# K, V and K's variances computed inside the state scan, with variance rows in four partition groups

## The edit

K's four tiles, the variance rows of K, and V's four tiles become nine tasks. TensorE does one in each of the scan states 2 to 10, in the bank that the spread of C uses, and ScalarE copies the result out two states later; the spread of C then comes behind the state's sum. The products that nobody reads go. Each variance row is kept in four groups of 32 partitions, one for each 128 tokens, so root and reciprocal act on 128 x 128 elements, and 16 products spread the rows of four tiles at once. K is scaled while LN3 runs, the factors of the head normalisation move from VectorE to ScalarE, and eight products that nobody reads (DENSE) stand ahead of the spreading of Q's rows. The diff, cut to its core:

```diff
@@ -63,12 +63,13 @@
 HALF = 2
-FILLERS = 4
 DCA_TURN = 2
 RG = 32
 B_AT, C_AT = DR, RG + DR
 JOIN_AT = (15, 23)
-K_THEN_Q = [4, 5, 6, 7, 0, 1, 2, 3]
+FIRST_TASK = 2
+TASKS = 2 * LT + 1
+DENSE = 8
...
+    sq, sqk = arena[:, 7], arena[:, 0]
+    Vn = arena[:, 0]
+    Pr = [arena[:, (1, 6)[s // 2], 2 * (s % 2):2 * (s % 2) + 2] for s in range(4)]
     PT = arena[:, 7:10].rearrange("p a (s q) l -> p (a s) q l", s=2)
...
@@ -597,6 +601,24 @@
                     act.wait_ge(conv_ready.sem, conv_ready.at(b, first + e + 1))
                     act.activation(U[:, e], conv[:, e], ACT.Silu, bias=vec("conv_b", e)).then_inc(u_ready.sem, 1)
                 load_table(ACT.Exp)
+            def keep_task(b, i):
+                if not 0 <= i < TASKS:
+                    return
+                act.wait_ge(kv_ready.sem, kv_ready.at(b, i + 1))
+                if i < KT:
+                    act.activation(K[i][:, 0:MAIN], ps[:, 5, 0:MAIN], ACT.Identity, bias=qkbias[:, KT + i:KT + i + 1])
+                    act.activation(K[i][:, MAIN:L], ps[:, 5, MAIN:L], ACT.Identity,
+                                   bias=qkbias[:, 2 * KT + i:2 * KT + i + 1]).then_inc(kv_sb.sem, 1)
+                    act.wait_ge(kv_sb.sem, kv_sb.at(b, i + 1))
+                    act.activation(sqk[:, i], K[i], ACT.Square).then_inc(sqk_ready.sem, 1)
+                elif i == KT:
+                    act.activation(sdk, ps[:, 5, 0:P], ACT.Copy).then_inc(kv_sb.sem, 1)
+                else:
+                    j = i - KT - 1
+                    n = P if j < LT - 1 else MAIN - 3 * P
+                    act.activation(Vn[0:n, j], ps[0:n, 5, :], ACT.Copy).then_inc(kv_sb.sem, 1)
             mixer_in(0, 0)
             for b in range(B):
@@ -625,6 +647,7 @@
                         i = act.activation(dA[n % 2][:, e, 1:L], delta[:, e, 1:L], ACT.Exp,
                                            scale=negA[:, e * DS + n:e * DS + n + 1])
                     i.then_inc(dA_ready.sem, 1)
+                    keep_task(b, n - 2 - FIRST_TASK)
                     if n < DS - 1:
                         act.wait_ge(c_ready.sem, c_ready.at(b, n + 1))
...
+                act.wait_ge(kv_sb.sem, kv_sb.at(b, KT + 1))
+                act.activation(sdk, sdk, ACT.Sqrt, bias=eps[:, 1:2]).then_inc(std_ready.sem, 1)
                 ln_root(b, 1)
...
-                                       bias=qkbias[:, i + KT:i + KT + 1]).then_inc(qc_ready.sem, 1)
+                def key_scaled(i):
+                    act.wait_ge(rb_used.sem, rb_used.at(b, i + 1))
+                    act.activation(K[i][:, 0:MAIN], K[i][:, 0:MAIN], ACT.Identity, bias=aff[:, 3:4], scale=aff[:, 2:3])
+                    act.activation(K[i][:, MAIN:L], K[i][:, MAIN:L], ACT.Identity, bias=aff[:, 5:6],
+                                   scale=aff[:, 4:5]).then_inc(qk_final.sem, 1)
+                def query_scaled(i):
+                    act.wait_ge(rb_used.sem, rb_used.at(b, KT + i + 1))
+                    act.activation(Q[:, i], Q[:, i], ACT.Identity, bias=aff[:, 1:2],
+                                   scale=aff[:, 0:1]).then_inc(qk_final.sem, 1)
+                for i in range(KT):
+                    key_scaled(i)
+                for i in range(KT):
+                    act.wait_ge(proj_ready.sem, proj_ready.at(b, i + 1))
+                    act.activation(Q[:, i], ps[:, 4 + i, :], ACT.Identity, bias=qkbias[:, i:i + 1]).then_inc(qc_ready.sem, 1)
                 act.wait_ge(var_ready.sem, var_ready.at(b, 1))
-                act.activation(sdr[:, :], ps[0:32, 4, :], ACT.Sqrt, bias=eps[0:32, 1:2]).then_inc(std_ready.sem, 1)
+                act.activation(sdr[:, :], ps[:, 0, 0:P], ACT.Sqrt, bias=eps[:, 1:2]).then_inc(std_ready.sem, 1)
                 load_table(ACT.Exp)
...
                 def exps(it):
...
+                for i in range(KT):
+                    query_scaled(i)
                 exps(0)
                 exps(1)
                 act.wait_ge(sd_used.sem, sd_used.at(b, 1))
...
@@ -830,9 +847,28 @@
                 def spread_c(n):
                     if n >= 1:
                         pe.wait_ge(c_sb.sem, c_sb.at(b, n))
-                        for _ in range(FILLERS):
-                            pe.matmul(ps[:, 5, :], identb[:, :], W3[:, 0, 0, :], start=True, stop=True)
                     spread(n, C_AT, c_ready, 5)
+                def task(i):
+                    if i < KT:
+                        for k in range(KC):
+                            pe.matmul(ps[:, 5, 0:MAIN], Wk[:, k, i * P:(i + 1) * P], ctx[:, k, 0:MAIN], start=(k == 0),
+                                      stop=(k == KC - 1))
+                        for k in range(KC):
+                            m = pe.matmul(ps[:, 5, MAIN:L], Wkd[:, k, i * P:(i + 1) * P], ctx[:, k, MAIN:L],
+                                          start=(k == 0), stop=(k == KC - 1))
+                    elif i == KT:
+                        pe.wait_ge(sqk_ready.sem, sqk_ready.at(b, KT))
+                        for c in range(LT):
+                            for k in range(KT):
+                                m = pe.matmul(ps[32 * c:32 * (c + 1), 5, 0:P], headvar[:, KT + k, :], sqk[:, k, c * P:(c + 1) * P],
+                                              start=(k == 0), stop=(k == KT - 1))
+                    else:
+                        j = i - KT - 1
+                        n = P if j < LT - 1 else MAIN - 3 * P
+                        for k in range(KC):
+                            m = pe.matmul(ps[0:n, 5, :], ctx[:, k, j * P:j * P + n], Wv[:, k, :], start=(k == 0), stop=(k == KC - 1))
+                    m.then_inc(kv_ready.sem, 1)
                 pe.wait_ge(xdr_ready.sem, xdr_ready.at(b, 1))
                 spread_b(0)
@@ -843,7 +879,14 @@
                 for n in range(DS):
                     if n + 3 < DS:
                         spread_b(n + 3)
-                    if n + 2 < DS:
+                    t = n - FIRST_TASK
+                    if t == 0 and b == 0:
+                        pe.wait_ge(centred_ready, len(centred))
+                        pe.wait_ge(loaded, 16 * len(loads))
+                    if 0 <= t < TASKS:
+                        pe.wait_ge(c_sb.sem, c_sb.at(b, n + 2))
+                        task(t)
+                    elif n + 2 < DS:
                         spread_c(n + 2)
                     if n < DS - 1:
                         pe.wait_ge(hc_ready.sem, hc_ready.at(b, n + 1))
@@ -857,6 +900,9 @@
                             i.then_inc(ysum_ready.sem, 1)
                     if n < DS - 1:
                         i.then_inc(hc_used.sem, 1)
+                    if 0 <= t < TASKS:
+                        pe.wait_ge(kv_sb.sem, kv_sb.at(b, t + 1))
+                        spread_c(n + 2)
                 for e in range(KT):
                     pe.wait_ge(yz_ready.sem, yz_ready.at(b, e + 1))
...
@@ -877,84 +923,66 @@
                                           start=(k == 0 and part == 0), stop=(k == KT - 1 and part == 2))
                     i.then_inc(ffn_ready.sem, 1)
...
+                def rows_out(first, bank, row):
+                    for i in range(KT):
+                        for c in range(LT):
+                            rows = slice(32 * c, 32 * (c + 1))
+                            m = pe.matmul(ps[:, bank + c, i * P:(i + 1) * P], headrow[rows, first + i, :], row[rows, :],
+                                          start=True, stop=True)
+                    m.then_inc(rb_ready.sem, 1)
+                pe.wait_ge(rrow_ready.sem, rrow_ready.at(b, 1))
+                rows_out(KT, 0, rk)
                 for t in range(LT):
                     pe.wait_ge(xn_ready.sem, xn_ready.at(b, t + 1))
                     for k in range(KT):
                         i = pe.transpose(ps[:, 4 + t, k * P:(k + 1) * P], xn[:, t, k * P:(k + 1) * P], ident[:, :])
                     i.then_inc(xT_ready.sem, 1)
...
+                def query_variance(i):
+                    pe.wait_ge(sq_ready.sem, sq_ready.at(b, i + 1))
+                    for c in range(LT):
+                        m = pe.matmul(ps[32 * c:32 * (c + 1), 0, 0:P], headvar[:, i, :], sq[:, i, c * P:(c + 1) * P],
+                                      start=(i == 0), stop=(i == KT - 1))
+                    return m
+                def dense(n, bank):
+                    for _ in range(n):
+                        pe.matmul(ps[:, bank, :], identb[:, :], W3[:, 0, 0, :], start=True, stop=True)
                 pe.wait_ge(xT_sb.sem, xT_sb.at(b, LT))
                 for e in range(KT):
                     for k in range(KT):
                         i = pe.matmul(ps[:, 4 + e, :], Wq[:, k, e * P:(e + 1) * P], xnT[:, k], start=(k == 0),
                                       stop=(k == KT - 1))
                     i.then_inc(proj_ready.sem, 1)
...
+                    if e == 0:
+                        pe.wait_ge(rb_used.sem, rb_used.at(b, KT))
                     else:
...
+                        query_variance(e - 1)
```

(96 more changed lines are left out.)

94 lines of the change are left out of this document (7 added, 87 removed).

## What the kernel has to compute

```python
def step(state, xs):                       # the scan: 16 states for each of 512 channels
    d_t, B_t, C_t, u_t = xs
    dA = jnp.exp(d_t[..., None] * A)
    state = state * dA + (d_t * u_t)[..., None] * B_t[:, None, :]
    y_t = jnp.einsum('ben,bn->be', state, C_t)
    return (state, y_t)
...
def _ln(t, w, b):                          # over the 32 elements of one head
    m = jnp.mean(t, axis=-1, keepdims=True)
    v = jnp.var(t, axis=-1, keepdims=True)
    return (t - m) * jax.lax.rsqrt(v + EPS) * w + b
...
y_dca = y[:, -DCA:, :]                     # y: the context, 512 x 256, without x in it
y_main = y[:, :-DCA, :]
kv_dca = (y_dca @ Wkv_dca + bkv_dca).reshape(b, DCA, 2, H, HD)
k_dca = _ln(kv_dca[:, :, 0], kn_dca_w, kn_dca_b)
v_dca = kv_dca[:, :, 1]
q = _ln((x @ Wq + bq).reshape(b, s1, H, HD), qn_w, qn_b)
kv = jnp.concatenate([y_main @ Wk + bk, y_main @ Wv + bv], axis=-1).reshape(b, s2, H, 2 * HD)
k = _ln(kv[..., :HD], kn_w, kn_b)
v = kv[..., HD:]
ctx = _attn(qT, k.transpose(0, 2, 1, 3), v.transpose(0, 2, 1, 3)) + DCA_WEIGHT * ctx_dca
...
x = x + tanh(g_xattn[0]) * scan(ctx_1024, _layernorm(x))
x = x + tanh(g_ffn[0]) * ternary_ffn(_layernorm(x))
x = x + tanh(g_xattn[1]) * attention(_layernorm(x), ctx_1024)     # its _layernorm is LN3
x = x + tanh(g_ffn[1]) * experts(_layernorm(x))
```

## Where the time went without the edit

| what | before |
|---|---|
| time, median of 3 runs | 2447.89 us |
| lowest run | 2440.96 us |
| the profiled execution, its own time | 2440.37 us |
| its span | 2438.6 us |
| mean granted TensorE clock | 0.886 of 2.4 GHz |
| TensorE busy | 1967.3 us (81%) |
| VectorE busy | 1623.8 us (67%) |
| ScalarE busy | 1188.6 us (49%) |
| GpSimd busy | 1127.1 us (46%) |

### Its profile

One profiled execution on the slowest core, in us unless ns is written; L12 is line 12 of the kernel. 1 busy time (PEld: TensorE's weight loads), 2 busy tenths in 40 slices (PEclk: granted clock), 3 DMA queues, 4 the chain that ended last, 5 costly groups with the idle time before them and its releaser, 6 DMA issues.

```text
span 2438.6 us, 34698 instructions
## 1 busy us (share of the span) xinstructions
PE 1967.3 (81%) x9632; PEld 1178.1 (48%) x9632; DVE 1623.8 (67%) x1982; ACT 1188.6 (49%) x2061; POOL 1127.1 (46%) x585
## 2 busy tenths in 40 slices
PE   3878996979996979996979999836588888878884
PEld 1333553334552334552334556303577777767773
DVE  7994567984659974357984556301578777777783
ACT  3442464442544433354433542000578888777783
POOL 5640351630542611351620540770467787776673
PEclk7898797989897989587989898958899999999997
DMA  5000000000000000000000005100577777676646
GB/s 196 0 0 1 9 1 1 0 0 2 8 1 1 0 1 11 1 1 0 0 0 1 1 1 190 31 5 26 134 161 152 156 162 160 145 160 141 133 53 104
DMA packets 52521, 131.34 MB, mean 54 GB/s; under 512 B 11258, under 2 KB 11706, under 8 KB 51270
## 3 DMA queue, kind: packets, MB, share of 16 engines
q0 software_dynamic: 32048, 62.79, 14.7%
q1 hardware_dynamic: 20374, 67.28, 8.2%
HBM read 203.33 MB, written 51.08 MB: 104 GB/s over the span
## 4 chain that ended last, share of the span: by engine, by line
PE 19%; issue 8%; DVE 8%; another core or an unknown queue 5%; SPq 3%; ACT 3%; DVEq 3%; ACTq 2%; DMA 1%; POOL 0%; POOLq 0%
PE ps L1124 6%; ACT wgup L739 2%; DVEq L1621 2%; PE ps L1081 2%; PE ps L985 2%; DVE arena L1326 1%; DVE arena L1329 1%; PE ps L956 1%; PE ps L1092 1%; DVE aTp L1636 1%; ACTq L738 1%; DMA region<-in_w_gu 1%; PE ps L1065 1%; PE ps L1013 1%
## 5 line engine op out<-in xcount | busy, mean ns | idle before, releaser
L518 POOL TENSOR_TENSOR arena<-arena,prob_scale 128x992 f32<-128x992 f32 x128 | 235.0, 1840 | 585.5 <-DVE prob_scale L1452 585.5
L512 POOL TENSOR_TENSOR arena<-arena,Cr 128x2048 f32<-128x2048 f32 (+1 forms) x60 | 263.3, 4388 | 289.2 <-DVE arena L1329 289.2
L550 POOL DMA_INDIRECT out<-region,meta x127 | 294.9, 2322 | 158.8 <-ACT region L771 119.7
L1124 PE MATMUL ps<-wgup,GTp 128*128 128x384 f32 x1524 | 303.6, 348 | 2.0 <-DVE GTp L1612 2.0
L1124 PE MATMUL ps<-wdnp,aTp 96*128 96x512 f32 x762 | 214.3, 417 | 109.8 <-DVE aTp L1636 107.5
L1622 DVE TENSOR_TENSOR wgup<-region,wgup 128x1536 fp32r<-128x1536 f32 x127 | 223.2, 1758 | 118.3 <-issue 92.4
L1124 PEld LDWEIGHTS ps<-wgup,GTp 128*128 128x128 f32 x1524 | 265.2, 192 | 4.1 <-DVE GTp L1612 2.9
L855 PE MATMUL ps<-arena,ident 128*128 128x512 f32 x512 | 247.0, 627 | 15.6 <-POOL arena L512 9.8
L542 POOL DMA_INDIRECT region<-Hd,meta x127 | 195.9, 1542 | 108.8 <-DMA meta<-listd 70.4
L1439 DVE TENSOR_REDUCE nm<-ps 128x2 f32<-128x992 f32 x128 | 151.8, 1189 | 126.1 <-PE ps L956 126.1
L739 ACT ACTIVATE wgup<-region 128x1536 fp32r x127 | 189.4, 1492 | 63.5 <-DMA region<-in_w_gu 34.5
(11 more groups left out here) (274 smaller groups left out, 3482.3 us busy)
## 6 DMA issues: line engine op xcount, KB each, us to landing
region<-in_w_gu SPq DMA_DIRECT2D x127, 768.0 KB
region<-in_w_dn SPq DMA_DIRECT2D x127, 384.0 KB
out<-region SPq DMA_DIRECT2D x1, 4352.0 KB, 14.4
Hd<-arena SPq DMA_DIRECT2D x16, 256.0 KB, 6.4
out<-X SPq DMA_DIRECT2D x16, 256.0 KB
out<-out POOLq DMA_DIRECT2D x1, 4096.0 KB, 22.7
X<-in_x SPq DMA_DIRECT2D x1, 3072.0 KB
ctx<-in_ctxT SPq DMA_DIRECT2D x4, 512.0 KB, 3.8
```

The lines of the kernel that those rows point to most:

```text
L512: pool.tensor_tensor(hs[n % 3][:, :e], hs[n % 3][:, :e], Cr[:, n % 2, :].unsqueeze(1).to_broadcast([P, e, L]), ALU.mult).then_inc(hc_ready ...
L518: pool.tensor_tensor(Pr[:, s, :, 0:MAIN], Pr[:, s, :, 0:MAIN], escale[:, s, :].unsqueeze(2).to_broadcast([P, 2, MAIN]), ALU.mult)\
L550: pool.indirect_dma_start((out, out2)[s % 2], bass.IndirectOffsetOnAxis(meta[:, s, 0:1].bitcast(U32), 0), Yb[:, s % 4], None, compute_op=A ...
L1124: ins = pe.matmul(out, a(pa), w(pw), start=(first and i == 0), stop=(last and i == 2))
```

## A guess before measuring

VectorE was taken to pace the scan, and a serial chain of 51.2 us to set the time behind LN3. 2447.89 less 50 us gives 2398, and allowing for less clock loss 2395 us; range 2362 to 2435 us.

## Measured

New time over old: 0.9606, so faster.

The changed kernel took 2365.73 us (median of 10 runs, 2357.66 to 2374.38), the kernel before 2466.67 us in the runs beside it: ratio 0.9606, 95% interval 0.9569 to 0.9643, about 97 us by the ratio and 101 by the medians.

A forecast was written before the change was run, and what follows sets the result against it.

The forecast's parts named there:

- The chain gains 18 us a batch: Behind LN3, from xn to first maxima: K, V and half the row work leave the serial chain, about 18 us a batch.
- Q and its transposes lose about 3 us to a lower clock: Behind LN3: without K's products TensorE is sparse ahead of Q, and a lower clock costs about 3 us.
- The scan pays 2 us of lag a batch and perhaps 1 of slow steps: In the scan: TensorE's task states outlast VectorE's 6.83 us; lag 2 us a batch, slow clock steps perhaps 1.
- The terms given for it: In a scan state: unused products free 1.04 us; a K task needs 1.83 for its main product and 0.5 beside it.
- The rival: In the scan's first task states: without padding TensorE stays at the lower clock, 25 us a batch, near 2495 us; slower: 0.08.
- The net of 12 to 13 us a batch, 50 in all: Over four batches: the chain's gain less the losses at Q and in the scan, 12 to 13 us each, 50 in all.
- The time: Whole kernel: 2447.89 less 50 gives 2398, with less clock loss 2395 us.

## Afterwards

### Why the prediction was right on the chain, and what it left out

The gain of 101 us in the medians (2466.67 to 2365.73 us) has two causes of about equal size. The first is the shorter chain behind LN3, from LN3's factors to the attention's first exponentials: 76.0 us less in four batches, of which 21.5 are lost again in the stretch behind it. The second is a lower TensorE clock in the attention loop: in some batches of the kernel before it stayed at the lower of its two levels for about 80 us, where 20 to 41 are usual, and such a long stretch costs some 28 us. The kernel before had one in its first profile and two in its second, the changed kernel none in its profile; its 10 runs lie within 17 us, less than one long stretch costs. An estimate of the split: the kernel before with a delay of 1.1 us a batch took 2423.1 us and had no long stretch in its profile; less that delay (4.4 us) it is 2418.7. From 2466.7 to there are 48 us for the long stretches, from there to 2365.7 are 53 for the chain. The second profile of the kernel before gives 53.4 and 54.5 us, with 7 lost elsewhere.

- *The chain gains 18 us a batch*: right. From LN3's factors to the first exponentials 51.47 us became 33.3, 31.6, 31.5 and 33.4, a mean gain of 19.0. With the variance rows in four partition groups but K and V left in place it was 43.4, so 8.1 us come with the rows and 10.9 are left for K and V leaving the chain. That edit also took out the unused products around the rows; taken out of the kernel before by themselves, with those among the scores over the extra context tokens, they shortened the chain by 1.4 us, so up to that much of the 8.1 is theirs.
- *Q and its transposes lose about 3 us to a lower clock*: mis-sized. In two batches the lower level lasted 6.8 us there, Q's first two tiles took 9.04 and 9.29 us in place of 7.13, and the chain was 1.8 us longer than in the other two. In those it lasted 3.4 us, over the transposes; what it cost there is not shown.
- *The scan pays 2 us of lag a batch and perhaps 1 of slow steps*: it paid nothing, 451.7 us against 451.8 in four batches. A state with one of K's tiles needs 7.15 us of TensorE against VectorE's 6.83, where about 7.1 was predicted. The terms given for it add up to 7.4; that 7.1 is near all the same comes from the two parts of a tile overlapping, so that they take 2.13 us and not 1.83 and 0.5. The state with K's variances took 7.43 us and not 8.5. The lag stayed inside the slack of the buffers. The slack is finite: with the four unused products put back into each state, a state took 8.0 us, VectorE waited 1.1 us in each, and the kernel was 30.4 us slower.
- *The rival, TensorE at the lower clock through the states with a task, 25 us a batch*: it did not come; the granted clock over 87 us of them was 0.98.
- *Left out of the sum*: the stretch from the first exponentials to the maxima over the 16 extra context tokens, 4.6 us before, 8.8 to 10.5 after, 21.5 us in all. I followed the chain to the exponentials and stopped. TensorE has gaps there once K and V are gone (busy for 25.84 of the 31.63 us ahead of that stretch, before for 49.11 of 51.46), the clock falls to the lower level, and the same products take twice as long (granted clock 0.51 in that stretch). With 13 unused products in the gaps it took 5.47 us at 1.00, and the median fell to 2356.0 us.
- *The net of 12 to 13 us a batch, 50 in all*: 76.0 less 21.5 is 54.5 us, 13.6 a batch. That the sum was near is luck, as errors cancelled: most of the 5 to 6 us a batch taken off for the clock at Q and for the scan did not come, and the 5.4 forgotten behind the exponentials did.
- *The time*: 2365.7 us and not 2395. The sum had no term for the long stretches, and the profiled execution of the kernel before, 2440.37 us, held one: batch 2 took 134 us from the maxima over the extra tokens to the last copy of probabilities, the others 105 to 111. I did not compare the batches. Its 28 us are about the 29 by which the forecast lay too high. That the time still lies in the range, 4 us above its lower end, is luck. And the gain is 101 us and not 50, as the kernel before met more long stretches in the comparison, at a median of 2466.67 us.

The long stretches belong to no part of the change. Two unused products more a batch, 0.43 us of TensorE ahead of the attention, took the changed kernel with 13 products from 2356.0 to 2423.7 us; five, 1.1 us, took the kernel before from 2463 to 2423 us. What goes with them is the moment at which the clock falls, to some tenths of a microsecond: over the 40 batches of all ten profiles it stayed down for 55 to 82 us in each of the five where it fell 4.03 to 4.48 us behind the start of the extra maxima, and for 20 to 34 us in each of the 23 where it fell 3.2 to 3.9 or 4.5 to 5.7 us behind. A fall ahead of the loop is no protection by itself. In batch 1 of the changed kernel it came 9.9 us ahead of the extra maxima and lasted 37.5 us; with the four unused products put back into the scan, one that came 9.7 us ahead lasted 58, and that batch took 10 us more. So that the changed kernel misses the long stretches is luck of its other durations. How the moment decides, and why it scatters between executions, these runs leave open.

The Trainium skill, TensorE: Matmul & The Clock Gate, section "What's actually happening", says that "the default state is throttled, and activity releases the throttle", and that where a program falls against the gate varies from run to run. The variation agrees with the traces: the same batch of the unchanged kernel took 111.5 us in one profile and 132.3 in the other. The release does not show in this loop: in a long stretch of the kernel before TensorE was busy, as the profile counts it, for 69.17 of 70 us, and the granted clock was 0.50 all the time.

### What to carry to other kernels

Work that does not depend on the running activation can go under a stage that another engine paces, up to the slack of its buffers: take out padding there, and price the lag per step against that slack (7.15 us of work against a step of 6.83 cost nothing over four such states, 8.0 cost 7.5 us a batch). When work leaves a chain, follow the engine that loses it past the point where the chain ends: its gaps can bring its clock down for what comes next. Compare repeated stages with one another before a change is judged: where equal work takes 105 and 133 us, a delay of half a microsecond to one can be worth tens, in either direction.

### What the runs showed of the hardware

One row of the second profile of the kernel before, in batch 2, is the plainest: TensorE nearly always busy, for 70 us, at the lower of the two levels, 1.2 GHz.

```profile
1000.00:1070.00 70.00, 69.17 (x366) 40.22 (x366) 29.14 (x45) 27.62 (x73) 28.98 (x16) 0.50 0.00 1
```

And products on separate groups of 32 partitions or columns overlap. In the changed kernel the records of four such products start 7 ns apart and last about 270 ns each: sixteen products that spread Q's rows, each from another row group than the last, took 1.17 us in all, and four variance products, each into another column group, 0.42 us, while K's sixteen in the scan, four in a row into the same group, took 2.46 us. This agrees with the Trainium skill, TensorEngine Tiling (Array Packing), section "Key Properties", by which different tiles can execute in parallel.
